# Graph network on one core: the radial layer's edge inputs as three 16-bit terms, made on GpSimd during the build

## The edit

While the build runs, GpSimd reads the edges' ten inputs (laid out flat over 128 partitions, in four chunks of 1980 columns), and writes each fp32 number as three bf16 terms: the number rounded, the remainder rounded, and what is then left. SyncE loads the chunks and stores the terms to memory. VectorE splits the layer's 10x100 weights in the same way; they go through memory into a stack of 90 rows, three times each of the three terms. In the tensor pass SyncE loads, for every four groups, the 30 rows of terms three times over, into partitions 0 to 89, and the first layer of a group is one bf16 product, 90x100 by 90x512, where it was one fp32 product, 10x100 by 10x512.

```diff
@@ -82,10 +82,16 @@
 GATE_STREAM = 4
 SAGE_COLS = 2048
 PARTS = 3
+STACK = PARTS * PARTS * BASIS
+ROUND_COLS = RING * GROUP_TILES * P
+EDGE_COLS = (GROUPS + LOOK) * GROUP_TILES * P
+SPLIT = 4
+SPLIT_COLS = BASIS * EDGE_COLS // P // SPLIT
 SLOT_ROWS = 2 * SLOTS + 1
 HOT_WIN = 64
 assert all(HOT_CUTS[n] % GROUP_TILES == 0 for n in (WIDE_WINDOWS, GATE_WINDOWS, SLIM_WINDOWS))
 assert DENSE_WINDOWS == STAGES * STAGE_WINDOWS and STEPS < COLD_GROUPS and 2 * BLOCKS < COLD_GROUPS
+assert SPLIT * SPLIT_COLS * P == BASIS * EDGE_COLS and STACK <= P
 assert MOST_TILES * P <= 2048
 assert ITERS == BLOCKS and TILES * P >= N_EDGES and REGION >= N_NODES + WIN and CHUNK * CHUNKS == NP
 
...
@@ -882,35 +888,31 @@
         gathered = gathers.sems
         hot_made, operands_made = s.sem("hot_made"), s.sem("operands_made")
         summed, added = s.sem("summed"), s.sem("added")
-        edge_in = s.sb("edge_in", [BASIS, 4, GROUP_TILES * P])
+        edge_terms = s.sb("edge_terms", [STACK, 2, ROUND_COLS], BF16)
         hidden = s.sb("hidden", [HID, 2, GROUP_TILES * P])
         y_ea0, y_ea1 = s.sb("y_ea0", [P, 2, GROUP_TILES, P]), s.sb("y_ea1", [P, GROUP_TILES, 3, MUL])
         w2_y0, dot = s.sb("w2_y0", [P, GROUP_TILES, MUL]), s.sb("dot", [P, GROUP_TILES, 2, MUL])
         prod_a, prod_b = s.sb("prod_a", [P, 2, GROUP_TILES, P]), s.sb("prod_b", [P, 2, GROUP_TILES, P])
         ea0_made, step, dotted = s.sem("ea0_made"), s.sem("step"), s.sem("dotted")
         hidden_ps, weight_ps = s.ps("hidden", [P, 2, 512]), s.ps("weight", [P, 2, 512])
-        edge_in_loaded = [s.sem(f"edge_in_loaded{h}") for h in range(4)]
+        terms_loaded = s.sem("terms_loaded")
         hidden_summed, hidden_made, weight_made = s.sem("hidden_summed"), s.sem("hidden_made"), s.sem("weight_made")
         n_acc = A
         block = s.block()
 
         @block.sync
         def _(sp):
-            for q in range(LOOK):
-                sp.dma_start(edge_in[:, q, :], extra["edge_in"][:, q * 512:(q + 1) * 512])\
-                    .then_inc(edge_in_loaded[q], 16)
-
-            def body(i):
-                for h in range(RING):
-                    q, r = i * RING + h, (h + LOOK) % 4
-
-                    if holds_back(q + LOOK - 4 + 1):
-                        sp.wait_ge(hidden_summed, q + LOOK - 4 + 1)
-                    sp.dma_start(edge_in[:, r, :], cols(extra["edge_in"], (q + LOOK) * 512, 512))\
-                        .then_inc(edge_in_loaded[r], 16)
-            looped(sp, ITERS, body)
-            for r in range(4):
-                sp.wait_ge(edge_in_loaded[r], 16 * (ITERS + (r < LOOK)))
+            for i in range(ITERS + 1):
+
+                if i >= 2:
+                    sp.wait_ge(hidden_summed, RING * (i - 1))
+                if i >= 1:
+                    sp.wait_ge(terms_loaded, 16 * PARTS * i)
+                wide = min(ROUND_COLS, EDGE_COLS - i * ROUND_COLS)
+                for j in range(PARTS):
+                    sp.dma_start(edge_terms[j * PARTS * BASIS:(j + 1) * PARTS * BASIS, i % 2, 0:wide],
+                                 extra["edge_terms"][:, i * ROUND_COLS:i * ROUND_COLS + wide]).then_inc(terms_loaded, 16)
+            sp.wait_ge(terms_loaded, 16 * PARTS * (ITERS + 1))
 
         @block.gpsimd
         def _(pool):
@@ -958,13 +960,11 @@
 
         @block.tensor
         def _(pe):
-            def hidden_layer(i, q, r4):
-
+            def hidden_layer(q, h, c):
 
                 if holds_back(q - 1):
                     pe.wait_ge(hidden_made, q - 1)
-                pe.wait_ge(edge_in_loaded[r4], 16 * i + 16)
-                nc.tensor.matmul(hidden_ps[0:HID, r4 % 2, :], extra["w_fc1"], edge_in[:, r4, :],
+                nc.tensor.matmul(hidden_ps[0:HID, h % 2, :], extra["w_terms"], edge_terms[:, c, h * 512:(h + 1) * 512],
                                  start=True, stop=True).then_inc(hidden_summed, 1)
 
             def weights(q, r):
@@ -977,15 +977,17 @@
                                            extra["w_fc2"], start=True, stop=True)
                 ins.then_inc(weight_made, 1)
 
+            pe.wait_ge(terms_loaded, 16 * PARTS)
             hidden_layer(0, 0, 0)
-            hidden_layer(0, 1, 1)
+            hidden_layer(1, 1, 0)
             weights(0, 0)
 
-            def body(i):
+            def body(i, c):
                 for h in range(RING):
                     q, r = i * RING + h, h % 2
-                    r4 = (h + LOOK) % 4
-                    hidden_layer(i + (1 if h + LOOK >= 4 else 0), q + LOOK, r4)
+                    if h + LOOK == RING:
+                        pe.wait_ge(terms_loaded, (i + 2) * (16 * PARTS))
+                    hidden_layer(q + LOOK, (h + LOOK) % RING, c if h + LOOK < RING else 1 - c)
                     weights(q + 1, (h + 1) % 2)
 
                     if holds_back((q - 1) * n_acc):
@@ -998,7 +1000,7 @@
                         ins = nc.tensor.matmul(sums[1][:, r, 0:WIN], prod_b[:, r, t, :], hot[:, r, t, :],
                                                start=first, stop=last)
                     ins.then_inc(summed, 1)
-            looped(pe, ITERS, body)
+            looped_pairs(pe, ITERS, body)
 
         @block.vector
         def _(dve):
@@ -1349,7 +1351,8 @@
     gathers.end_phase([G * n for n in slot_uses])
 
 
-def build_phase(nc, name, key, low, wide_iota, dense, stages, dense_stored):
+def build_phase(nc, name, key, low, wide_iota, dense, stages, dense_stored, edge_in, edge_terms, room):
+
 
     RINGS = 3
     with Scope(nc, name) as s:
@@ -1357,11 +1360,35 @@
         hot_key = s.sb("hot_key", [P, RINGS, KEYS], BF16)
         counts = s.ps("counts", [P, 2, 4 * 512])
         hot_made, counted, evacuated = s.sem("hot_made"), s.sem("counted"), s.sem("evacuated")
-        summed = s.sem("summed")
+        edges_loaded, split_step, split_done, split_stored = (s.sem(n) for n in ("edges_loaded", "split_step", "split_done", "split_stored"))
+        left = room[0][:, 0:3 * SPLIT_COLS].rearrange("p (k c) -> p k c", k=3)
+        parts = room[1][:].bitcast(BF16)[:, 0:2 * PARTS * SPLIT_COLS].rearrange("p (k t c) -> p k t c", k=2, t=PARTS)
         block = s.block()
 
         def staged(c):
             return stages[c][:, 0:NP].bitcast(F16).rearrange("p (b d) -> p b d", d=STAGE_COLS)
+
+        @block.gpsimd
+        def _(pool):
+            done = 0
+
+            def after(ins):
+
+                nonlocal done
+                done += 1
+                ins.then_inc(split_step, 1)
+                pool.wait_ge(split_step, done)
+
+            for q in range(SPLIT):
+                x, c = left[:, q % 3, :], q % 2
+                pool.wait_ge(edges_loaded, 16 * (q + 1))
+
+                if q >= 2:
+                    pool.wait_ge(split_stored, 16 * (q - 1))
+                after(nc.gpsimd.tensor_copy(parts[:, c, 0, :], x))
+                after(nc.gpsimd.tensor_tensor(x, x, parts[:, c, 0, :], ALU.subtract))
+                after(nc.gpsimd.tensor_copy(parts[:, c, 1, :], x))
+                nc.gpsimd.tensor_tensor(parts[:, c, 2, :], x, parts[:, c, 1, :], ALU.subtract).then_inc(split_done, 1)
 
         @block.vector
         def _(dve):
@@ -1405,6 +1432,23 @@
 
         @block.sync
         def _(sp):
+            def load_edges(q):
+                if q > 0:
+                    sp.wait_ge(edges_loaded, 16 * q)
+                sp.dma_start(left[:, q % 3, :], edge_in[:, q * SPLIT_COLS:(q + 1) * SPLIT_COLS]).then_inc(edges_loaded, 16)
+
+            def store_terms(q):
+                sp.wait_ge(split_done, q + 1)
+
+                if q > 0:
+                    sp.wait_ge(split_stored, 16 * q)
+                sp.dma_start(edge_terms[:, :, q * SPLIT_COLS:(q + 1) * SPLIT_COLS].rearrange("t p c -> p t c"),
+                             parts[:, q % 2, :, :]).then_inc(split_stored, 16)
+
+            for q in range(3):
+                load_edges(q)
+            store_terms(0)
+            load_edges(3)
             for q in range(STAGES):
                 c = q % 2
                 sp.wait_ge(evacuated, (q + 1) * STAGE_WINDOWS)
@@ -1413,6 +1457,9 @@
                     sp.wait_ge(dense_stored, 16 * q)
                 sp.dma_start(dense[:, :, q * STAGE_COLS:(q + 1) * STAGE_COLS].rearrange("b p d -> p b d"), staged(c))\
                     .then_inc(dense_stored, 16)
+                if q < SPLIT - 1:
+                    store_terms(q + 1)
+            sp.wait_ge(split_stored, 16 * SPLIT)
 
 
 def sage_pass(nc, gathers, name, table, width, hot_windows, idx, rel, iota_half, bases, hot_bases, dense, room, aggs, own,
@@ -1698,6 +1745,23 @@
         self.gathered = nc.alloc_semaphore("far_gathered", 250)
         self.missed = sb("far_missed", [P, DENSE_TILES], BF16)
         self.gathers = 0
+
+
+def split_weights_phase(nc, weights, left, terms):
+
+    with Scope(nc, "split_weights") as s:
+        step = s.sem("step")
+        block = s.block()
+
+        @block.vector
+        def _(dve):
```

(30 more changed lines are left out.)

## What the kernel has to compute

```python
x0s = y0[edge_src]
x1s = y1[edge_src]
h = jax.nn.silu(edge_length_embedded @ W_fc1 * (1.0 / math.sqrt(N_BASIS)))   # [E, 10] @ [10, 100]
w = h @ W_fc2 * (1.0 / math.sqrt(N_HID))                                     # [E, 100] @ [100, 128]
w1, w2, w3, w4 = (w[:, 0 * MUL:1 * MUL], w[:, 1 * MUL:2 * MUL], w[:, 2 * MUL:3 * MUL], w[:, 3 * MUL:4 * MUL])
...
mid0a = w1 * x0s * ea0
mid0b = w4 * jnp.einsum('eum,em->eu', x1s, ea1) * (1.0 / math.sqrt(3.0))
mid1a = (w2 * x0s)[:, :, None] * ea1[:, None, :]
mid1b = w3[:, :, None] * x1s * ea0[:, None, :]
...
agg = jax.ops.segment_sum(edge_features, edge_dst, num_segments=N)
```

## The kernel as it stood

| | before |
|---|---|
| median of 3 runs | 5730.21 us (5730.08 to 5730.53) |
| profiled execution, its own time | 5720.61 us |
| its span | 5718.7 us |
| PE busy | 3997.4 us (70%) |
| DVE busy | 2949.0 us (52%) |
| POOL busy | 3082.8 us (54%) |
| ACT busy | 1208.4 us (21%) |
| mean granted TensorE clock | 0.816 of full speed |

### Profiler output for the unedited kernel

The page is one execution under the profiler, slowest core; times in us unless marked ns, Lnnn a source line. Parts: engine busy times, 40 slices in busy tenths (PEclk is TensorE's granted clock), DMA queues, the critical chain, the costliest instruction groups (busy, mean ns, idle before and its releaser), DMA issues. The chain is left out here.

```text
span 5718.7 us, 77643 instructions
## 1 busy us (share of the span) xinstructions
PE 3997.4 (70%) x23984; PEld 2600.8 (45%) x23985; DVE 2949.0 (52%) x9195; ACT 1208.4 (21%) x2576; POOL 3082.8 (54%) x3080
## 2 busy tenths in 40 slices
PE   8987888888876767651110268868888588885885
PEld 3445666666655444430100234444555455553443
DVE  8985555565544666565746623262343523434234
ACT  1472222322322434330100100020000200002112
POOL 0006666666624757546556355536666466664654
PEclk9997777788876989865555589978999788987996
DMA  2472111111112333211121167627766477764773
GB/s 71 119 225 82 48 48 47 48 48 48 48 43 78 101 83 101 67 32 45 37 59 45 37 224 222 190 80 215 214 205 203 132 210 210 213 194 154 228 225 100
DMA packets 437628, 682.92 MB, mean 119 GB/s; under 512 B 67824, under 2 KB 298330, under 8 KB 436566
## 3 DMA queue, kind: packets, MB, share of 16 engines
q1 hardware_dynamic: 310486, 366.12, 20.7%
q0 software_dynamic: 126848, 313.13, 19.0%
HBM read 579.41 MB, written 99.58 MB: 119 GB/s over the span
## 5 line engine op out<-in xcount | busy, mean ns | idle before, releaser
L1491 POOL DMA_INDIRECT pass_rows<-table_sage,src_idx x1320 | 1290.6, 978 | 785.3 <-issue 326.7
L924 POOL DMA_INDIRECT pass_rows<-table_tensor,src_idx x784 | 786.4, 1003 | 394.9 <-issue 211.1
L1616 DVE TENSOR_TENSOR pass_scaled_sums<-pass_sums_ps,rc 128x128 f32<-128x128 f32 x532 | 135.9, 287 | 1287.2 <-PE pass_sums_ps L1581 778.9
L1557 PE MATMUL pass_dense_ps<-x 128*128 128x512 f16 x2352 | 607.9, 413 | 44.7 <-DMA x<-table_sage 29.5
L1581 PE MATMUL pass_sums_ps<-pass_hot,pass_rows 128*128 128x128 bf16 x6384 | 467.0, 227 | 177.6 <-issue 176.8
L1121 POOL DMA_INDIRECT pass_rows<-table_gate,src_idx x404 | 420.0, 1040 | 295.6 <-issue 108.7
L1557 PE MATMUL pass_dense_ps<-rb 128*128 128x512 f16 x2352 | 534.5, 383 | 25.9 <-DMA rb<-table_sage 25.8
L1581 PEld LDWEIGHTS pass_sums_ps<-pass_hot,pass_rows 128*128 128x128 bf16 x6384 | 412.4, 102 | 272.1 <-issue 206.4
L2231 POOL DMA_INDIRECT sort_rows<-table_sort,slot_idx x392 | 383.5, 978 | 259.5 <-issue 113.4
L996 PE MATMUL pass_sums_ps<-pass_hot,pass_prod_a 128*128 128x128 f32 x1568 | 381.2, 332 | 191.5 <-DVE pass_prod_b L823 115.9
L2248 PE MATMUL sort_turned_ps<-ident,sort_out 128*128 128x128 f32 x98 | 46.5, 475 | 539.6 <-DVE sort_out L2310 371.3
(11 more groups left out here) (317 smaller groups left out, 6859.4 us busy)
## 6 DMA issues: line engine op xcount, KB each, us to landing
rb<-dense SPq DMA_DIRECT2D x196, 512.0 KB
x<-dense SPq DMA_DIRECT2D x196, 256.0 KB
x<-table_sage SPq DMA_DIRECT2D x196, 192.0 KB
dense<-rc SPq DMA_DIRECT2D x8, 3136.0 KB, 13.5
dense<-re SPq DMA_DIRECT2D x8, 3136.0 KB, 12.8
pass_counts<-dense SPq DMA_DIRECT2D x98, 256.0 KB
pass_rows<-table_sage,src_idx POOLq DMA_INDIRECT x1320
rb<-table_sage SPq DMA_DIRECT2D x196, 96.0 KB
```

Of the source, the lines that this page charges most:

```text
L924: nc.gpsimd.indirect_dma_start(rows[:, h, t, :], None, table, bass.IndirectOffsetOnAxis(ap=idx[:, at:at + 1], axis=0)).then_inc(gathered[h ...
L1491: nc.gpsimd.indirect_dma_start(rows[:, h, t, :], None, table, bass.IndirectOffsetOnAxis(ap=idx[:, at:at + 1], axis=0)).then_inc(gathered[h ...
L1557: ins = nc.tensor.matmul(dense_ps[:, a * super_cols + at:a * super_cols + at + 512], table_ring[:, k, from_table:from_table + P], counts_r ...
```

## On the chip

Change in run time: +0.68%.

The changed kernel is slower by 0.68%: the ratio of its times to those of before is 1.0068, with a 95% interval of 1.0053 to 1.0083. Its median is 5769.52 us (10 runs), that of before, timed beside it, 5730.15 us (10 runs).

A forecast was written before the change was run, and what follows sets the result against it. The prediction took TensorE and GpSimd's gathers to share the tensor pass's limit, and VectorE to bound the build. It summed -125 (pass) + 40 (build) + 8 (weights and boundaries) = -77 us, to 5653 us, between 5600 and 5705 us.

The forecast's parts named there:

- A faster TensorE gives the pass back 125 us: Tensor pass: of about 165 us that GpSimd waits beyond its own issue, a faster TensorE returns 125 us.
- TensorE's relief: Tensor pass: the 16-bit first layer takes 75 to 100 us in place of 255.0, relieving TensorE of about 170 us.
- Where the clock is low TensorE stays the limit: Tensor pass: TensorE still limits at low clock despite its relief, so 125 us come back, not 165.
- GpSimd's issue is a floor of 5.1 us a group that the pass can come close to: Tensor pass: four gathers at 1.27 us make 5.1 us a group against 5.97 taken; the change can't hurry GpSimd.
- The split costs the build 40 us by halting VectorE: Build: 55 us of GpSimd casts and subtractions may halt VectorE's 16-bit comparisons through shared memory; 40 us charged.
- Splitting the weights and their way through memory cost 8 us: Weight handling: splitting, the round trip through memory and three more phase boundaries add about 8 us.
- The way to the other side: Whole kernel: pass returns only 50 us, build grows 55, boundaries 12, ending at 5747 us; slower given 0.06.

## Review

### Why the prediction was wrong

The main cause of the measured outcome: the change frees TensorE in a pass that GpSimd's gathers hold back, so that it returns 13 us there, while the split on GpSimd holds VectorE up for 45.6 us in the build, and the handling of the weights adds 11. With the gathers replaced by plain loads of the same size, issued by SyncE, the same relief was worth 99.5 us. With the split's arithmetic cut to 60 of 1980 columns and the rest of the change kept, the kernel took the time of the kernel before (ratio 1.0000, interval 0.9988 to 1.0012).

**A faster TensorE gives the pass back 125 us: wrong, it was 13.** This is the step that failed. In the kernel before TensorE was busy 973 of 1170 us in the pass, GpSimd waited some 165 us beyond its own issue for TensorE's sums, and both were read as time that TensorE's products took. TensorE's relief was sized about right (183 us less busy in the whole kernel, 170 foretold), but the pass went from 1179 to 1166 us. A 16-bit first layer alone, without the split and the larger loads, gave 12 us, so the loads did not eat the gain. With the plain loads the same relief took the pass from 784 to 684 us. Gathers cost the changed kernel's pass 1166 - 684 = 482 us. While they run, what the others wait for is less TensorE's work than its completion, the semaphore update that tells them of it: in the median the update came about 2.7 us after the product's recorded end, against 0.01 us without gathers, and VectorE's wait for weights was 238 us against none. A wait that ends with a TensorE semaphore was taken for a wait for TensorE's arithmetic.

The Trainium skill, page "Perfetto Trace Analysis", section "Tensor Engine Instruction (MATMUL, LD_WEIGHTS)", says that a matmul's recorded end is computed and not observed, and that the semaphore goes up only once PSUM has acknowledged the writes. In this case's build the two agree to 0.01 us in the median; in the pass with gathers they don't, and the update decides.

**Where the clock is low TensorE stays the limit: not borne out.** In the pass of the kernel before, TensorE was granted the low one of its two levels (1.2 of 2.4 GHz) for 477 us and was busy for 394 of them, and the full one for 702 us and was busy for 582: 83% at either, so it wasn't the limit all along at either. The changed kernel's pass kept its pace with 160 us less of TensorE busy in each 1000 us, at the same mean clock of 0.80. Nor does the clock explain the pace: where the full level was granted, a group took 5.5 us in the changed kernel (694 us for 125.5 groups) and 3.4 us in the same kernel with plain loads. With plain loads, where TensorE (old layer) or VectorE (new layer) hardly idled, the mean clock was 0.98. That the waiting brings the low clock with it fits this, and no run shows it apart from the gathers.

**GpSimd's issue is a floor of 5.1 us a group that the pass can come close to: not borne out.** The issue is there (793.0 + 230.5 us over 196 groups of four tiles, 5.2 us), but the pass stayed at 5.9 us a group. Seven groups of rows in flight in place of four left it at 1183 us, so the depth of the gathers' ring isn't what keeps the pass off the floor. With three gathers a group GpSimd's issue is 3.8 us and the pass takes 4.9 us. The pass so stays 0.7 us a group above GpSimd's issue with four gathers and 1.1 us with three.

**The split costs the build 40 us by halting VectorE: right, it was 45.6.** GpSimd works 52.9 us on the split, and the build grows by 45.6 us. The loss is VectorE's stalls: its small comparison, 0.25 us in the median, lasted 3.95 us beside GpSimd's subtraction of 4.32 us. With the arithmetic cut to 60 of 1980 columns and its loads and stores kept, the build was back at 382 us. The Trainium skill, page "SBUF — State Buffer", section "Who interferes with whom", states that VectorE in a two-port mode and GpSimd share a pair of ports, which whoever issues first holds for its whole instruction; the trace agrees, since the stalled comparisons end where GpSimd's operations end.

**Splitting the weights and their way through memory cost 8 us: too little, it was 11.** VectorE stood 12.79 us between its work on the weights and the next phase, where it had stood 0.30 us. Most of that is the store of the weight terms, whose landing had to be awaited before the loads of the stack could be issued, 8.7 us after it.

**The way to the other side.** The prediction named one, at 5747 us: the pass gives back only 50 us, the build grows by 55 us, the boundaries cost 12. The build and the boundaries came out lower and still it was worse, as the pass gave back 13.

What stays open is why TensorE's completions come late while gathers are in flight. They aren't late in the build, nor with plain loads that move the same bytes into the same tiles. The number of gathers matters (median 1.65 us with three, 2.7 us with four), their ring's depth hardly (2.6 us with seven groups in flight). Gathers by themselves don't bring the whole delay: in the next pass of the kernel before, from 2000 to 2400 us, GpSimd issued nearly as many of them (248 in 400 us, where the tensor pass has 270) and the median delay was 0.2 us. Whether plain loads issued by GpSimd in place of SyncE would bring it wasn't tried, so the row-by-row addressing and the issuing engine aren't told apart. Whether three sets of operands between VectorE and TensorE in place of two would hide the lateness wasn't tried. That it is the lateness that holds the pass above GpSimd's issue is argued from the waits; no run removes the one without the other.

### What to carry to other kernels

Before an engine is relieved, look whether the others wait for its work or for the news of it: where another engine's wait ends microseconds after the recorded end of the instruction that it waits for, less work there buys little. Take the suspected pacemaker away altogether (here the gathers) and see whether the relief shows. And work given to an idle GpSimd isn't free beside VectorE's 16-bit comparisons: here 52.9 us of it cost 45.6 us where VectorE was the limit. Don't look for such a cost among idle times, since it stands there as long instructions.

### What the runs showed of the hardware

- A product's semaphore rose 0.01 us after its recorded end in the median in the build and in the passes with plain loads, and 2.2 to 2.8 us after in the tensor pass with four gathers a group. In the next pass, with nearly as many gathers in the same time, it was 0.2 us.
- Gathers through GpSimd cost the pass 395 us with the old first layer (1179 against 784) and 482 us with the new one (1166 against 684). GpSimd's own issue adds up to 1024 us in the changed kernel's pass (793.0 + 230.5).
- A 16-bit comparison of 128 columns lasted up to 3.95 us, in place of 0.25, beside a GpSimd subtraction of 1980 columns; in those 160 us, 30 to 190, TensorE was busy 127 us at a mean granted clock of 0.84, where it had been busy all 160 us at 1.00.
- The mean granted clock was 0.98 in the pass with plain loads and 0.80 with four gathers a group, with the same products.
